# A gated two-layer cross-attention block: score lead of three chunks, four exponential sets, a later turn of the queries, a router in two column tiles

## What was changed

The scores of the second attention are issued three chunks ahead of the product, and the exponentials rotate through four sets instead of three; the fourth set lies where the first attention's transposed probabilities were. The queries of the first layer are transposed one value chunk later. The tokens are no longer stored twice for the router: each of its matmuls is done as two, one for each half of the output partitions.

```diff
@@ -60,6 +60,7 @@
 HR = HH1 // 2
 QR = HR * S
 PSETS = 3
+ESETS = 4
 VW = D1 + 1
 NR, NSH, TOPK = 32, 2, 6
 NE = NR + NSH
@@ -188,7 +189,7 @@
         wo = at("wo", 0, [2, 2, HPG, H])
         qb_hi = at("q1_blocks_hi", 0, [KC, HR, S], F32R)
         qb_lo = at("q1_blocks_lo", KC * QR, [KC, HR, S], F32R)
-        p = at("p1", 2 * KC * QR, [PSETS, 2, KC * QR])
+        p = [at(f"p1_{n}", (n + 1) * 2 * KC * QR, [2, KC * QR])[:, :, :] for n in range(ESETS - 1)]
         w2t = at("e_w2_tail", 4 * KC * QH, [2, H])
 
         at = area("area_q", 3 * FW // 2)
@@ -217,13 +218,15 @@
         wq1 = at("wq1", 0, [KC, H])
         wo1 = at("wo1", KC * H, [H1 // HR, H])
 
-        pT = sb("probsT", [CH, 2, 2, QG])
+        at = area("area_pT", 2 * 2 * QG)
+        pT = at("probsT", 0, [2, 2, QG])[:CH]
+        p.append(at("p1_last", 0, [2, KC * QR])[:, :, :])
         at = area("area_oT", NH * TP)
         ksq = at("k_sq", 0, [2, NKV * HD])
         oT = at("oT", 0, [NH, TP])
         x = sb("x", [TP, H])
         xn = sb("xn", [TP, H])
-        xnT = sb("xnT", [P, KC, 2, TP])
+        xnT = sb("xnT", [P, KC, TP])
         ident = sb("ident", [P, P])
         small = sb("small", [P, SW])
         smallb, smalli = small.bitcast(BF16), small.bitcast(I32)
@@ -539,7 +542,7 @@
             for c in range(NC):
                 if c == XT_AT:
                     act.wait_ge(xt_done, 1)
-                    act.copy(xnT[:, :, 0, :], ps[6][:, 0:KC * TP].rearrange("p (c s) -> p c s", c=KC)).then_inc(xt_copied, 1)
+                    act.copy(xnT[:, :, :], ps[6][:, 0:KC * TP].rearrange("p (c s) -> p c s", c=KC)).then_inc(xt_copied, 1)
                 act.wait_ge(k_biased, c + 1)
                 if c >= 2:
                     act.wait_ge(k_summed, c - 1)
@@ -642,7 +645,7 @@
 
 
             act.wait_ge(xt_done, 2)
-            act.copy(xnT[:, :, 0, :], ps[4][:, 0:KC * TP].rearrange("p (c s) -> p c s", c=KC)).then_inc(xt_copied, 1)
+            act.copy(xnT[:, :, :], ps[4][:, 0:KC * TP].rearrange("p (c s) -> p c s", c=KC)).then_inc(xt_copied, 1)
             for o in range(KC):
                 act.wait_ge(q1_done, o + 1)
                 act.activation(q1_hi[:, o, :], ps[4 + o][:, 0:S], ACT.Identity, bias=bq1[:, o:o + 1]).then_inc(q1_ready, 1)
@@ -653,17 +656,16 @@
                 if c == 1:
                     keys1_high(5)
                 act.wait_ge(s1_done, c + 1)
-                if c >= PSETS:
-                    act.wait_ge(pv1_done, c - PSETS + 1)
+                if c >= ESETS:
+                    act.wait_ge(pv1_done, c - ESETS + 1)
                 b = 2 * (c % PSETS)
                 for r0, r1 in ((0, 2),) if c < NC - 1 else ((0, 1), (1, 2)):
-                    act.activation(p[:CH, c % PSETS, r0:r1], psum[:CH, b + r0:b + r1, 0:KC * QR], ACT.Exp,
+                    act.activation(p[c % ESETS][:CH, r0:r1], psum[:CH, b + r0:b + r1, 0:KC * QR], ACT.Exp,
                                    bias=e_bias[:, c:c + 1], scale=e_scale[:, c:c + 1]).then_inc(exp1_done, 1)
 
 
             act.wait_ge(xt_done, 3)
-            act.copy(xnT[:, :, :, :], ps[4][:, 0:KC * TP].rearrange("p (c s) -> p c s", c=KC).unsqueeze(2)
-                     .broadcast_to([P, KC, 2, TP])).then_inc(xt_copied, 1)
+            act.copy(xnT[:, :, :], ps[4][:, 0:KC * TP].rearrange("p (c s) -> p c s", c=KC)).then_inc(xt_copied, 1)
             act.wait_ge(sent_set, 3)
             act.wait_ge(rmax_ready, 1)
             act.activation(pr[:, 0:NR], lg[:, :], ACT.Exp, bias=rmx[:, 0:1], accum_out=rps[:, 0:1]).then_inc(rexp_done, 1)
@@ -728,7 +730,7 @@
                 for n in range(2):
                     for kc in range(KC):
                         for k in range(2):
-                            mm = pe.matmul(ps[6 + n][k * TP:(k + 1) * TP, :], xnT[:, kc, 0, :],
+                            mm = pe.matmul(ps[6 + n][k * TP:(k + 1) * TP, :], xnT[:, kc, :],
                                            wq[:, kc, k * 1024 + n * 512:k * 1024 + (n + 1) * 512],
                                            start=kc == 0, stop=kc == KC - 1)
                     mm.then_inc(q_done, 1)
@@ -790,8 +792,6 @@
                     columns_of_tokens(1, 6)
                 if c == Q_AT:
                     queries()
-                if c == Q_AT + 4:
-                    queries_to_columns()
 
 
             def values(gk, between):
@@ -844,6 +844,7 @@
 
 
             project(1, NC - 3)
+            queries_to_columns()
             keys_to_columns(NC - 3)
             project(1, NC - 2)
             keys_to_columns(NC - 2)
@@ -969,7 +970,7 @@
             pe.wait_ge(o1w_in, 48)
             for o in range(KC):
                 for c in range(KC):
-                    mm = pe.matmul(ps[4 + o][:, 0:S], wq1[:, c, o * P:(o + 1) * P], xnT[:, c, 0, 0:S],
+                    mm = pe.matmul(ps[4 + o][:, 0:S], wq1[:, c, o * P:(o + 1) * P], xnT[:, c, 0:S],
                                    start=c == 0, stop=c == KC - 1)
                 mm.then_inc(q1_done, 1)
             values1(5, 1, 2)
@@ -1004,7 +1005,7 @@
                     for r in range(HR):
                         col = o * QR + r * S
                         mm = pe.matmul(ps[6][32 * r:32 * r + VW, j * S:(j + 1) * S], v1[:CH, c, HR * j + r, :],
-                                       p[:CH, c % PSETS, r1, col:col + S],
+                                       p[c % ESETS][:CH, r1, col:col + S],
                                        start=c == 0 and j == 0, stop=c == NC - 1, tile_position=(0, 32 * r),
                                        skip_group_check=True)
                 mm.then_inc(pv1_done, 1)
@@ -1021,11 +1022,10 @@
             pe.wait_ge(v1_copied, PAIRS)
             scores1(1)
             keys1(5, 1, 2)
+            scores1(2)
             for c in range(NC):
-                if c < NC - 3:
-                    scores1(c + 2)
-                if c == NC - 4:
-                    scores1(NC - 1)
+                if c < NC - PSETS:
+                    scores1(c + PSETS)
                 values1_product(c)
             pe.wait_ge(k1_lo_ready, 2 * NSB)
             pe.wait_ge(bv1_ready, 1)
@@ -1050,8 +1050,8 @@
             pe.wait_ge(xt_copied, 3)
             pe.wait_ge(misc_in, 16)
             for c in range(KC):
-                mm = pe.matmul(ps[6][:, 0:NR], xnT[:, c].rearrange("p a s -> p (a s)"), rw[:, c, :],
-                               start=c == 0, stop=c == KC - 1)
+                for k in range(2):
+                    mm = pe.matmul(ps[6][k * TP:(k + 1) * TP, 0:NR], xnT[:, c, :], rw[:, c, :], start=c == 0, stop=c == KC - 1)
             mm.then_inc(lg_done, 1)
 
             def hidden(b):
@@ -1062,7 +1062,7 @@
                 cols = block_cols(b)
                 for c in range(KC):
                     for k in range(2):
-                        mm = pe.matmul(ps[H_BANKS[b % len(H_BANKS)]][k * TP:(k + 1) * TP, 0:cols.stop - cols.start], xnT[:, c, 0, :],
+                        mm = pe.matmul(ps[H_BANKS[b % len(H_BANKS)]][k * TP:(k + 1) * TP, 0:cols.stop - cols.start], xnT[:, c, :],
                                        w1[b][:, c, k, :], start=c == 0, stop=c == KC - 1)
                 mm.then_inc(h_done, 1)
 
@@ -1427,7 +1427,7 @@
                     beside_attention(BESIDE.index(c))
                 for r0, r1 in ((0, 2),) if c < NC - 1 else ((0, 1), (1, 2)):
                     dve.wait_ge(exp1_done, c + r1 if c == NC - 1 else c + 1)
-                    part_p = p[:CH, c % PSETS, r0:r1]
+                    part_p = p[c % ESETS][:CH, r0:r1]
                     dve.tensor_scalar(part_p, part_p, E_LO, E_HI, ALU.max, ALU.min).then_inc(p1_ready, 1)
             dve.wait_ge(pv1_done, NC)
             heads = ps[6][:, 0:H1 // HR * S]
```

## What the kernel has to compute

```python
x = x + tanh(g_xattn[0]) * L0_xattn(layernorm(x), ctx)   # 16 heads of 128, 4 key heads, 1500 context rows
x = x + tanh(g_ffn[0])   * L0_ffn(layernorm(x))          # ternary weights, Hadamard transform
x = x + tanh(g_xattn[1]) * L1_xattn(layernorm(x), ctx, mask)
x = x + tanh(g_ffn[1])   * L1_ffn(layernorm(x))          # 32 routed experts (top 6) + 2 shared

# L1_xattn: 16 heads of 16
scores = clip(q @ k.T / sqrt(16), -50, 50)
scores = clip(where(attend, scores, -10000), -50, 50)
delta = (softmax(scores) @ v) @ Wo.T + bo
return layernorm(residual_scale * delta) * gamma + beta

# L1_ffn, the router
probs = softmax(flat @ router_w + router_b)              # top 6 of 32, made to sum to 1
```

## Baseline

| what | before |
|---|---|
| time, median of 3 runs | 183.84 us (183.71 to 183.91) |
| the profiled execution's own time | 183.84 us |
| its span on the slowest core | 182.1 us |
| spans of the eight cores | 180.9 to 182.1 us |
| TensorE matmul busy | 175.5 us (96%) |
| VectorE busy | 120.5 us (66%) |
| ScalarE busy | 92.9 us (51%) |
| exponentials of the second attention (line 660) | 13.2 us in 13 |
| their clamps (line 1431) | 7.7 us in 13 |

### Profiler output for the unedited kernel

One profiled execution on the slowest core, in us unless ns is written; L12 is line 12 of the kernel. 1 busy time (PEld: TensorE's weight loads), 2 busy tenths in 40 slices (PEclk: granted clock), 3 DMA queues, 4 the chain that ended last, 5 costly groups with the idle time before them and its releaser, 6 DMA issues.

```text
span 182.1 us, 3859 instructions; the slowest of 8 cores (180.9 to 182.1 us)
## 1 busy us (share of the span) xinstructions
PE 175.5 (96%) x1562; PEld 137.1 (75%) x1562; DVE 120.5 (66%) x336; ACT 92.9 (51%) x144; POOL 40.0 (22%) x45
## 2 busy tenths in 40 slices
PE   7999999999999999999999999999999898999994
PEld 7688876587777898998989887788788763327993
DVE  0576887699989996848954075965776568796000
ACT  2574565288975679762862434742787700002220
POOL 0007987748940160000410020001000002000000
DMA  5999999500000392989706999009555558000000
GB/s 133 231 291 329 331 321 225 145 4 5 0 0 0 76 308 81 281 276 286 245 8 182 298 280 354 17 0 250 98 158 155 150 148 247 36 4 0 0 4 13
DMA packets 16786, 27.17 MB, mean 149 GB/s; under 512 B 863, under 2 KB 12049, under 8 KB 16386
## 3 DMA queue, kind: packets, MB, share of 16 engines
q1 hardware_dynamic: 16266, 26.59, 50.3%
q10 hardware_dynamic: 504, 0.35, 0.9%
HBM read 26.88 MB, written 0.06 MB: 148 GB/s over the span
## 4 chain that ended last, share of the span: by engine, by line
PE 80%; DVE 10%; ACT 7%; issue 2%; POOL 0%; DVEq 0%; ACTq 0%
PE psum L708 11%; PE psum L811 10%; PE psum L758 7%; PE psum L1091 6%; PE psum L1065 6%; PE psum L824 5%; PE psum L992 4%; PE psum L772 4%; PE psum L888 3%; PE psum L902 3%; PE psum L690 3%; PE psum L1006 3%; PE psum L841 2%; PE psum L731 2%; PE psum L720 2%
## 5 line engine op out<-in xcount | busy, mean ns | idle before, releaser
L811 PE MATMUL psum<-probsT,v 125*128 125x224 f32 x96 | 22.7, 363 | 0.1
L460 POOL TENSOR_TENSOR k_r<-k_var,minus_half 125x4 f32<-125x4 f32 x12 | 14.1, 1174 | 19.9 <-DVE k_var L1192 19.8
L811 PEld LDWEIGHTS psum<-probsT,v 125*128 125x128 f32 x96 | 16.3, 190 | 1.7 <-issue 0.9
L758 PE MATMUL psum<-kT_hi_lo,qT_hi 128*112 128x500 f32 x48 | 17.0, 405 | 0.2 <-DVE s_max L1236 0.2
L584 ACT COPY probsT<-psum 125x448 f32<-125x448 f32 x17 | 9.0, 531 | 15.5 <-PE psum L824 15.5
L708 PE MATMUL psum<-w_hi,ctx_hi 128*125 128x512 f32 x40 | 16.7, 418 | 0.0
L1236 DVE CUSTOM_DVE_ANT_0 probs<-psum,mask 112x500 f32<-112x500 f32 x24 | 15.8, 673 | 1.3 <-issue 1.3
L708 PE MATMUL psum<-w_lo,ctx_hi 128*125 128x512 f32 x40 | 15.8, 395 | 0.0
L708 PE MATMUL psum<-w_hi,ctx_lo 128*125 128x512 f32 x40 | 15.8, 394 | 0.0
L660 ACT ACTIVATE p<-psum,m_exp_bias,m_exp_scale 125x896 f32<-125x896 f32 (+1 forms) x13 | 13.2, 1041 | 2.8 <-PE psum L992 2.6
L824 PEld LDWEIGHTS psum<-ident,probs 112*125 112x125 f32 x96 | 14.0, 189 | 0.5
(11 more groups left out here) (239 smaller groups left out, 385.0 us busy)
## 6 DMA issues: line engine op xcount, KB each, us to landing
e_w<-in_e_w SPq DMA_DIRECT2D x10, 512.0 KB, 5.2
e_w<-in_e_w SPq DMA_DIRECT2D x6, 768.0 KB, 11.9
wq<-in_L_Wq SPq DMA_DIRECT2D x1, 2048.0 KB, 15.7
wo<-in_L_Wo SPq DMA_DIRECT2D x4, 512.0 KB, 7.2
e_b<-in_e_b SPq DMA_DIRECT2D x2, 748.0 KB, 8.9
e_w<-in_e_w SPq DMA_DIRECT2D x2, 640.0 KB, 12.0
ctx_raw<-in_ctxT SPq DMA_DIRECT2D x5, 250.0 KB, 8.8
w_raw<-in_w_kv SPq DMA_DIRECT2D x4, 256.0 KB, 6.1
```

Of the source, the lines that this page charges most:

```text
L460: pool.tensor_tensor(r, kvar[:, c % SLOTS, :], mhalf[:CH, 0:NKV], ALU.pow).then_inc(kr_ready, 1)
L758: mm = pe.matmul(ps[m % 3][:TT, 0:SB], qq[:, 2 * u:2 * u + 2, :].rearrange("p h s -> p (h s)"), kT[:, u // 2, part, n * SB:(n + 1) * SB], ...
L811: mm = pe.matmul(ps[6 + gk % 2][:, 0:QG], V[:CH, c, gk * HD:(gk + 1) * HD], pT[:, r % 2, cc, :], start=c == 0, stop=c == NC - 1)
```

## On the chip

New time over old: 1.0119, so slower.

The change made the kernel slower: 185.95 us (median of 4 runs, 185.37 to 186.44) against 183.78 us before, a ratio of 1.0119 with a 95% interval of 1.0102 to 1.0136.

A forecast was written before the change was run, and what follows sets the result against it. The prediction took TensorE to bound the kernel in the second attention's steady stretch. It summed 0.65 us (loop ends), 0.3 us (queries) and 0.1 us (router) to 1.05 us, giving 182.8 us, range 182.2 to 183.5 us.

The forecast's parts named there:

- The ends of the loop: Second attention's loop: scores three ahead fill TensorE's 0.21 us start gap, and four sets free the last exponential; 0.65 us gained.
- The clamp, the last product and everything up to the output hang on that exponential, so they move with it: After the second attention's last exponential: all work up to the output comes earlier with it, carrying the ends' 0.65 us.
- The queries' later turn: Before the first scores: removes 0.43 us of TensorE's wait for scaled queries, of which about 0.3 us survives.
- The router: ScalarE's copy of 0.37 us shrinks to half its elements, four narrower matmuls replace two; 0.1 us gained.
- The way to the other side that was named, scores waiting for the exponential of their own bank,: Second attention's loop: waits of 0.15 us in each of ten chunks cost 1.5 us, giving 184.3 us; chance of slower 0.07.

## Review

### Why the prediction was wrong

The forecast was 182.8 us, faster, from three gains; measured were 185.95 us. The main cause of the loss: TensorE ran out of instructions inside the second attention's loop, for up to 2.8 us on a core, because the longer score lead moved the expert weights' loads, released by the count of finished scores, onto its instruction loads. In all 55 such waits of the runs TensorE went on 1.2 to 1.6 us after the end of a packet on the instructions' own DMA queue. Putting 172 instructions ahead of the kernel moved the waits by 84 instructions, which is 256, the size of a load, less 172. In the changed kernel, releasing three of those loads one chunk later, with nothing else changed, gave 182.46 us, 1.26 us below the kernel before; so the three gains were there. Releasing them one chunk earlier in the kernel before gave 186.64 us against 183.72 us.

- **The ends of the loop, counted at 0.65 us.** The mechanism was right. With the fourth set the last exponential waits for its scores only, and on an undisturbed core it starts 0.89 us earlier, counted from the eviction of the last keys (12.40 against 13.29 us). The 0.21 us of waiting ahead of chunk 1's product is gone there too. The step sized it somewhat low.
- **"The clamp, the last product and everything up to the output hang on that exponential, so they move with it": the step that failed.** On the slowest core nothing moved. TensorE had waited 0.58 us for instructions in chunk 4's product, and the last exponential started 13.25 us after the eviction of the last keys, about as late as before. Then the last product stood still after three matmuls for 2.14 us, until 146.84 us. It hung on its instructions. A block of 256 was used up in about 2.5 us at the loop's end, where before it took about 3.6 us (from about 141.46 us, 127 recorded matmuls earlier, to the third matmul of the last product at about 145.06 us). Before, that hid a load recorded 0.7 to 1.4 us after the block's end; now it hid hardly any delay. The next block was late, by 1.5 to 2.5 us, on the three cores where weight packets ran at that moment. With all those weights loaded behind the loop, TensorE waited for instructions at the loop's end on one core only, for 0.17 us.
- **What the forecast did not ask.** The prediction read which wait of TensorE ends last, but not what counts the scores. The weights' releases count them, so an earlier score is also an earlier transfer of 512 KB.
- **The queries' later turn, counted at 0.3 us.** From the start of the transposed keys of chunk 8 to the first scores 5.52 us passed before (45.55 to 51.07) and 5.30 us after (44.47 to 49.77): 0.22 us. The limit by the low parts of the queries was seen rightly: they ended at 49.66 us, 0.11 us ahead of those scores.
- **The router, counted at 0.1 us.** With the queries' turn and the router alone it gave 0.40 us (1.35 to 0.95 us from the tokens' transpose to the hidden layer), as the copy fell to 0.27 us and the eight recorded narrow matmuls took 0.42 us in place of 0.63 us. The time of these two parts alone fell by 0.66 us.
- **The way to the other side that was named, scores waiting for the exponential of their own bank,** was not seen: TensorE is busy through all of 131 to 143 us on an undisturbed core. The loss came by another way and was larger: 185.95 us against the 184.3 us named there.
- **After the wait the clock added to it.** On the slowest core the granted clock was 0.50 from 147 to 150 us, the level of 1.2 GHz, and the bias and output matmuls ran slowly. Compared with another core that waited but kept 1.00, this cost about 1.15 us, beside 2.7 us of waits. The Trainium skill, "TensorE: Matmul & The Clock Gate" (Part 1: The HAM clock gate), says that the activity monitor lets either 4 or 8 of every 8 clock pulses through and never a number between; the 0.50 of that stretch agrees.

Open: why only some cores meet the collision in one execution. They begin the loop up to 0.9 us apart, but nothing here fixes that start. Also open is how weight packets hold back an instruction load: on core 3 none was recorded in the first 0.9 of the 2.5 us that the load came late. What makes up the 1.2 to 1.6 us from the packet's end to TensorE's next instruction is not shown either.

### What to carry to other kernels

When a reorder moves work that a semaphore counts, look up everyone who waits on that count: a transfer paced by it moves as well. In a stretch of many small instructions the instruction stream is a resource: 256 instructions used up in 2.5 us leave no room for a load of 16 KB that comes late beside weights. A wait put down to issue in the middle of a run of matmuls, often on some cores only and a fixed number of instructions apart, is the mark of it; move the transfers, not the compute.

### What the runs showed of the hardware

TensorE's instructions came as packets of about 16 KB on a DMA queue of their own, one for every 256 instructions, and a late one stopped it for up to 2.44 us (the longer lead alone). In all 55 waits for instructions in these traces it went on 1.2 to 1.6 us after the packet's end. With no weight loads in the loop a block used up in about 2.5 us was still nearly free: 0.17 us on one core of eight. With weight loads beside them, a packet was recorded 2.5 us after the block's end (core 3 of the changed kernel). Three transfers of 512 KB, released 1.36 us sooner or later, decided between 182.46 and 185.95 us for the changed kernel, though TensorE's work and the bytes moved were the same.
